# Three token attentions: which engine subtracts the largest scores before the exponential

### What does this kernel compute?

```python
scores = jnp.einsum('bhqd,bhkd->bhqk', q, k) / np.sqrt(HEAD_DIM)   # + mask
attn = jax.nn.softmax(scores, axis=-1)       # exp(s - max) / sum
out = jnp.einsum('bhqk,bhkd->bhqd', attn, v)
```

### Which lines change?

For row tile 0, ACT takes the exponential straight from PSUM, in four instructions of one head each (128x64), with the negated maximum as bias. For row tile 1, PE adds the negated maxima to the bank with one more matmul (identity times the maxima, broadcast along the keys), and ACT takes the exponential from PSUM. For tiles 2 and 3, DVE subtracts as before, each right behind its own reduction. The scale of the scores moves into the queries. The copies of the turned tiles: DVE takes 0, 1 and 3, ACT takes 2. PE's order is now turn 0, turn 1, attend 0, turn 2, attend 1, turn 3, attend 2, attend 3. The warming matmuls behind the scores go from 4, 3 and 6 to 0, 0 and 2. In the first self-attention, the context is transposed into another bank, ahead of the residual matmul, and ACT copies it behind the exponentials.

```diff
-WARM_S0, WARM_S1, WARM_S2 = 4, 3, 6
+WARM_S2 = 2
...
-    def __init__(self, k, name, keys, values, scale):
-        self.k, self.keys, self.v, self.scale = k, keys, values, scale
-        names = "scores_done largest_ready shifted exp_done turned copied_even copied_odd values_done normed normed_turned"
-        (self.scores_done, self.largest_ready, self.shifted, self.exp_done, self.turned, self.copied_even, self.copied_odd, self.values_done, self.normed,
+    def __init__(self, k, name, keys, values):
+        self.k, self.keys, self.v = k, keys, values
+        names = "scores_done largest_ready lowered shifted exp_done turned copied_dve copied_act values_done normed normed_turned"
+        (self.scores_done, self.largest_ready, self.lowered, self.shifted, self.exp_done, self.turned, self.copied_dve, self.copied_act, self.values_done, self.normed,
          self.normed_turned) = (k.sem(f"{name}_{n}") for n in names.split())
         self.SC, self.TB = k.psum[:, 0:R, :], [k.psum[:, b, 0:P] for b in (4, 6)]
         self.ON = [k.psum[:, b, 0:P] for b in range(KC)]
...
                 for b in range(BC):
                     tok = slice(S * b, S * b + S)
                     last = nc.tensor.matmul(self.SC[tok, r, hh * P:(hh + 1) * P], k.qT[rows, hh, tok], self.keys[rows, hh, :, tok],
-                                            start=False, stop=True, skip_group_check=True)
+                                            start=False, stop=r != 1, skip_group_check=True)
             last.then_inc(self.scores_done, 1)
+
+    def lower(self, pe):
+
+        k, nc = self.k, self.k.nc
+        pe.wait_ge(self.largest_ready, 2)
+        nc.tensor.matmul(self.SC[:, 1, 0:4 * S].rearrange("p (h n) -> p h n", n=S), k.ident[:, :], k.rowmax[:, 1, :].unsqueeze(2).broadcast_to([P, 4, S]),
+                         start=False, stop=True, skip_group_check=True).then_inc(self.lowered, 1)
 
     def turn(self, pe, r):
         k, nc = self.k, self.k.nc
...
         k, nc = self.k, self.k.nc
         half = PAIRS // KC
 
-        pe.wait_ge(self.copied_odd if r % 2 else self.copied_even, r // 2 + 1)
+        pe.wait_ge(*((self.copied_dve, 1), (self.copied_dve, 2), (self.copied_act, 1), (self.copied_dve, 3))[r])
         for hh in range(2):
             for b in range(BC):
                 tok, pair = slice(S * b, S * b + S), 2 * r + hh
...
 
     def turn_and_attend(self, pe, operands=None):
 
+        self.lower(pe)
         self.turn(pe, 0)
         self.turn(pe, 1)
         if operands is not None:
             operands()
         self.attend(pe, 0)
+        self.turn(pe, 2)
+        self.attend(pe, 1)
+        self.turn(pe, 3)
         for r in range(2, R):
-            self.turn(pe, r)
-        for r in range(1, R):
             self.attend(pe, r)
         keep_warm(self.k, pe, WARM_STEP, bank=7)
 
...
 
 
 
+
+
+
     def exponentials(self, act):
         k, nc = self.k, self.k.nc
-
-        def copy(r):
-            act.wait_ge(self.turned, r + 1)
-            nc.scalar.activation(k.pT[:, r, :, :], self.SC[:, r, 0:2 * P].rearrange("p (h n) -> p h n", n=P), ACT.Copy).then_inc(self.copied_even, 1)
-
-        for r in range(R):
-            act.wait_ge(self.shifted, r + 1)
-            nc.scalar.activation(k.probs[:, r, :], k.probs[:, r, :], ACT.Exp, scale=self.scale).then_inc(self.exp_done, 1)
-            if r % 2:
-                copy(r - 1)
-
-
-
-    def shift(self, dve):
-
+        act.wait_ge(self.largest_ready, 1)
+        for h in range(4):
+            head = slice(S * h, S * h + S)
+            ins = nc.scalar.activation(k.probs[:, 0, head], self.SC[:, 0, head], ACT.Exp, bias=k.rowmax[:, 0, h:h + 1])
+        ins.then_inc(self.exp_done, 1)
+        act.wait_ge(self.lowered, 1)
+        nc.scalar.activation(k.probs[:, 1, :], self.SC[:, 1, 0:4 * S], ACT.Exp).then_inc(self.exp_done, 1)
+        for r in (2, 3):
+            act.wait_ge(self.shifted, r - 1)
+            nc.scalar.activation(k.probs[:, r, :], k.probs[:, r, :], ACT.Exp).then_inc(self.exp_done, 1)
+        act.wait_ge(self.turned, 3)
+        nc.scalar.activation(k.pT[:, 2, :, :], self.SC[:, 2, 0:2 * P].rearrange("p (h n) -> p h n", n=P), ACT.Copy).then_inc(self.copied_act, 1)
+
+    def largest(self, dve):
         k, nc = self.k, self.k.nc
         SC = self.SC[:, :, 0:4 * S].rearrange("p r (h n) -> p r h n", n=S)
-
-        def largest(r):
+        for r in range(R):
             dve.wait_ge(self.scores_done, r + 1)
-            nc.vector.tensor_reduce(k.rowmax[:, r, :], SC[:, r, :, :], AX.X, ALU.max).then_inc(self.largest_ready, 1)
-
-        largest(0)
-        for r in range(R):
-            if r + 1 < R:
-                largest(r + 1)
-            dve.wait_ge(self.largest_ready, r + 1)
-            nc.vector.tensor_tensor(k.probs[:, r, :].rearrange("p (h n) -> p h n", n=S), SC[:, r, :, :],
-                                    k.rowmax[:, r, :].unsqueeze(2).broadcast_to([P, 4, S]), ALU.subtract).then_inc(self.shifted, 1)
-
-    def copy_odd(self, dve):
-
+            nc.vector.tensor_reduce(k.rowmax[:, r, :], SC[:, r, :, :], AX.X, ALU.max, negate=True).then_inc(self.largest_ready, 1)
+            if r >= 2:
+                dve.wait_ge(self.largest_ready, r + 1)
+                nc.vector.tensor_tensor(k.probs[:, r, :].rearrange("p (h n) -> p h n", n=S), SC[:, r, :, :],
+                                        k.rowmax[:, r, :].unsqueeze(2).broadcast_to([P, 4, S]), ALU.add).then_inc(self.shifted, 1)
+
+    def copy_turned(self, dve):
         k, nc = self.k, self.k.nc
-        for r in range(1, R, 2):
+        for r in (0, 1, 3):
             dve.wait_ge(self.turned, r + 1)
-            nc.vector.tensor_copy(k.pT[:, r, :, :], self.SC[:, r, 0:2 * P].rearrange("p (h n) -> p h n", n=P)).then_inc(self.copied_odd, 1)
+            nc.vector.tensor_copy(k.pT[:, r, :, :], self.SC[:, r, 0:2 * P].rearrange("p (h n) -> p h n", n=P)).then_inc(self.copied_dve, 1)
 
...
-        add_residual(k, Y)
         if rotary:
             pe.wait_ge(i["ctx"], LOADS["ctx"])
-            turn_context(k, pe, KT[:, 0:D])
-        keep_warm(k, pe, WARM_S0 if rotary else WARM_S1, bank=5)
+            turn_context(k, pe, CT)
+        residual = add_residual(k, Y)
...
-            nc.scalar.activation(k.qT[:, :, :], KB[:, 0:D].rearrange("p (c n) -> p c n", n=P), ACT.Copy).then_inc(q_ready, 1)
+            nc.scalar.activation(k.qT[:, :, :], KB[:, 0:D].rearrange("p (c n) -> p c n", n=P), ACT.Copy, scale=float(HD) ** -0.5).then_inc(q_ready, 1)
...
-        if rotary:
-            copy_context(k, act, KT[:, 0:D])
         heads.exponentials(act)
+        if rotary:
+            copy_context(k, act, CT)
...
-        heads.shift(dve)
-        heads.copy_odd(dve)
+        heads.largest(dve)
+        heads.copy_turned(dve)
```

More of the change, by code:

```diff
@@ L143, in allocate @@
     k.kTm2, k.vblk2 = sb("kTm2", [P, KC, 2, P]), sb("vblk2", [P, BC, PAIRS, VC])
-    k.bkm1, k.bkm2, k.bq2 = sb("bkm1", [P, 2, KC]), sb("bkm2", [P, 2, KC]), sb("bq2", [P, KC])
+    k.bkm1, k.bkm2, k.bq = sb("bkm1", [P, 2, KC]), sb("bkm2", [P, 2, KC]), sb("bq", [P, 2, KC])
     k.xqT, k.oqT = sb("xqT", [P, KC, P], BF16), sb("oqT", [P, KC, P], BF16)
@@ L288, in add_residual @@
 def add_residual(k, bank):
-    k.nc.tensor.matmul(bank, k.ident[:, :], k.x[:, :], start=True, stop=False, skip_group_check=True)
+    return k.nc.tensor.matmul(bank, k.ident[:, :], k.x[:, :], start=True, stop=False, skip_group_check=True)
 def load_all(k, sp):
@@ L463, in self_attention @@
     nc = k.nc
-    heads = Heads(k, name, k.kTm, k.vblk, float(HD) ** -0.5)
+    heads = Heads(k, name, k.kTm, k.vblk)
     norm = TurnedNorm(k, name, heads.TB)
@@ L471, in self_attention @@
     KT, KB, QB, VB = (k.psum[:, b, :] for b in range(4, 8))
-    Y = QB[:, 0:D]
+    Y, CT = QB[:, 0:D], QB[:, D:2 * D]
     wv, wo = (k.w0v, k.w0o) if rotary else (k.w1v, k.w1o)
@@ L552, in tensor @@
             pe.wait_ge(residual_biased, 1)
-        add_residual(k, Y)
         if rotary:
             pe.wait_ge(i["ctx"], LOADS["ctx"])
-            turn_context(k, pe, KT[:, 0:D])
-        keep_warm(k, pe, WARM_S0 if rotary else WARM_S1, bank=5)
+            turn_context(k, pe, CT)
+        residual = add_residual(k, Y)
+        if rotary:
+            residual.then_inc(k.ctx_turned, 1)
         def operands():
@@ L563, in operands @@
                 pe.wait_ge(k.made, 3)
-                pe.wait_ge(k.ctxT_ready, 1)
         heads.turn_and_attend(pe, operands)
@@ L570, in tensor @@
             pe.wait_ge(i["w0o"], 16)
+            pe.wait_ge(k.ctxT_ready, 1)
         for kc in range(KC):
@@ L598, in scalar @@
             for c in range(KC):
-                ins = nc.scalar.activation(k.qT[:, c, :], KT[:, c * P:(c + 1) * P], ACT.Identity, bias=k.biascol[:, c:c + 1])
+                ins = nc.scalar.activation(k.qT[:, c, :], KT[:, c * P:(c + 1) * P], ACT.Identity, bias=k.bq[:, 0, c:c + 1], scale=float(HD) ** -0.5)
             ins.then_inc(q_ready, 1)
@@ L608, in scalar @@
         ins.then_inc(v_ready, 1)
```

(15 more changed lines are left out.)

### What does the profiler show before the change?

The page is one execution under the profiler, slowest core; times in us unless marked ns, Lnnn a source line. Parts: engine busy times, 40 slices in busy tenths (PEclk is TensorE's granted clock), DMA queues, the critical chain, the costliest instruction groups (busy, mean ns, idle before and its releaser), DMA issues.

```text
span 116.1 us, 2228 instructions; the slowest of 8 cores (114.4 to 116.1 us)
## 1 busy us (share of the span) xinstructions
PE 104.6 (90%) x841; PEld 72.6 (63%) x841; DVE 69.0 (59%) x206; ACT 52.5 (45%) x156; POOL 11.8 (10%) x30
## 2 busy tenths in 40 slices
PE   6988999889999999899988989989898899999960
PEld 2245566366666547799685837734544598999740
DVE  5446877789987957136645295576896384206310
ACT  5104747898896968743604663211701350220000
POOL 4201301790000002000001000100000100000000
PEclk9999999999999999999999999999999999999997
DMA  2899999999999940000000000000000000000001
GB/s 59 160 238 284 314 322 336 321 369 313 378 315 302 362 159 2 6 0 0 0 0 0 6 0 0 0 6 3 0 0 0 6 0 0 0 0 0 0 0 51
DMA packets 4508, 12.51 MB, mean 108 GB/s; under 512 B 1409, under 2 KB 2401, under 8 KB 3730
## 3 DMA queue, kind: packets, MB, share of 16 engines
q1 hardware_dynamic: 4498, 12.37, 34.0%
HBM read 12.23 MB, written 0.13 MB: 107 GB/s over the span
## 4 chain that ended last, share of the span: by engine, by line
PE 61%; issue 15%; DVE 12%; ACT 3%; DMA 3%; POOL 1%; SPq 1%; POOLq 1%; DVEq 0%; ACTq 0%
PE psum L1331 10%; PE psum L953 6%; PE psum L788 6%; PE psum L776 5%; PE psum L1353 5%; PE psum L796 4%; DMA ident<-c_ident_dram 3%; PE psum L997 3%; ACT xprob L843 3%; PE psum L385 2%; DVE rowmax L430 2%; PE psum L573 2%; PE psum L373 2%; PE psum L520 2%; PE psum L239 2%
## 5 line engine op out<-in xcount | busy, mean ns | idle before, releaser
L283 PE MATMUL psum<-one 128*128 128x512 bf16 x70 | 20.2, 417 | 0.9 <-POOL one L479 0.9
L843 ACT ACTIVATE xprob<-psum,negmax 128x256 f32<-128x256 f32 x32 | 14.9, 476 | 2.6 <-DVE negmax L891 2.2
L283 PEld LDWEIGHTS psum<-one 128*128 128x128 bf16 x70 | 7.1, 106 | 8.2 <-issue 2.7
L891 DVE TENSOR_REDUCE negmax<-psum 128x2 f32<-128x512 f32 x15 | 10.1, 683 | 1.9 <-PE psum L776 1.8
L788 PE MATMUL psum<-ident,xprob 128*128 128x128 f32 x64 | 9.5, 282 | 0.7 <-ACT xprob L843 0.7
L788 PEld LDWEIGHTS psum<-ident,xprob 128*128 128x128 f32 x64 | 6.8, 140 | 4.5 <-ACT xprob L843 2.3
L232 POOL TENSOR_TENSOR rstd<-moments,minushalf 128x1 f32<-128x1 f32 x5 | 3.0, 609 | 56.1 <-DVE moments L206 56.1
L776 PE MATMUL psum<-keys,xn 32*128 32x256 f32 x64 | 8.0, 400 | 0.3 <-ACT xprob L843 0.3
L872 DVE COPY xpT<-psum 128x512 f32<-128x512 f32 x12 | 8.1, 679 | 0.0
L430 DVE TENSOR_REDUCE rowmax<-psum 128x4 f32<-128x256 f32 x12 | 4.7, 415 | 3.7 <-PE psum L365 3.7
L1331 PE MATMUL psum<-xnT,wmg 128*128 128x128 f32 (+1 forms) x52 | 6.7, 280 | 0.0
(11 more groups left out here) (218 smaller groups left out, 184.6 us busy)
## 6 DMA issues: line engine op xcount, KB each, us to landing
wmg<-wmg_dram SPq DMA_DIRECT2D x1, 1632.0 KB, 12.4
wmu<-wmu_dram SPq DMA_DIRECT2D x1, 1632.0 KB, 17.8
wmd<-wmd_dram SPq DMA_DIRECT2D x1, 1536.0 KB, 19.4
wgate<-wgate_dram SPq DMA_DIRECT2D x1, 1024.0 KB, 9.6
wup<-wup_dram SPq DMA_DIRECT2D x1, 1024.0 KB, 13.0
wdown<-wdown_dram SPq DMA_DIRECT2D x1, 1024.0 KB, 14.8
raw<-raw_dram SPq DMA_DIRECT2D x1, 512.0 KB, 7.1
w1qk<-w1qk_dram SPq DMA_DIRECT2D x1, 512.0 KB, 14.8
```

Source lines behind the costliest of these rows:

```text
L283: k.nc.tensor.matmul(k.psum[:, bank, :], k.one[:, :].broadcast_to([P, P]), k.one[:, :].broadcast_to([P, 512]), start=True, stop=True)
L843: last = nc.scalar.activation(k.xprob[:, n % 4, qc, :], scores_of(n, qc), ACT.Exp, bias=k.negmax[:, n, qc:qc + 1], accum_out=k.xsum[:, qc, ...
L891: nc.vector.tensor_reduce(k.negmax[:, n, :], SB[:, n % R, :, :], AX.X, ALU.max, negate=True).then_inc(max_ready, 1)
```

### How long did it take before?

| what | us |
|---|---|
| time, median of 3 runs (lowest to highest) | 118.12 (118.02 to 118.15) |
| the profiled execution, its own time | 117.84 |
| its span, slowest core (core 3) | 116.1 |
| PE matmul busy | 104.6 (90%) |
| DVE busy | 69.0 (59%) |
| ACT busy | 52.5 (45%) |
| `rowmax` reductions (L430), 12 of 128x256 | 4.7 |
| exponentials (L417), 12 of 128x256 | 4.7 |
| granted clock of core 3, others | 0.994, 0.999 to 1.0 |

### What was expected?

VectorE and TensorE were taken to bound each token attention in turns. Losses of 0.28, 0.28 and 0.39 summed to 0.95, taken as 0.7, giving 118.8 us, range 118.0 to 119.3, with chance 0.63 for slower.

### What happened to the run time?

Run time went up by 0.86%.

| | before | with the change |
|---|---|---|
| time, median (lowest to highest) | 118.15 (118.02 to 118.23), 5 runs | 119.12 (118.79 to 119.57), 5 runs |
| ratio, 95% interval | | 1.0086 [1.0055, 1.0117] |
| the profiled execution | 117.84 | 119.22 |
| its span, slowest core | 116.1 (core 3) | 117.4 (core 5) |
| its spans, median of the 8 cores | 114.65 | 116.25 |

What follows compares the result with a forecast made beforehand.

Steps and rivals of the forecast that it cites:

- VectorE's two subtractions fewer don't bring the first attend forward: In the token attentions, copy 0 on VectorE runs from 69.0 to 69.4, so attend 0 starts at 69.45 against 69.55.
- The exponentials end 0.4 earlier, and this lead isn't used: In each attention the exponentials end some 0.4 earlier, but their turns stand behind attend 0, so the lead goes unused.
- Turn and attend alternating serialise the last copy: In TensorE's new order, copy 3 starts at 70.99 (before 70.60) and attend 3 ends at 71.78 against 71.50.
- The sum of 0.28, 0.28 and 0.39 us lost in the three attentions: Loss of 0.28 in each self-attention and 0.39 in the cross attention, where VectorE's chain follows copy 3; sum 0.95.
- Taking 0.7 and not 0.95: Over the three attentions, a loss of 0.7 instead of the summed 0.95, as the alternation estimate is least sure.
- Fewer warming matmuls and the moved context copy fill time in which nothing waits for them: Context copy moved behind the exponentials and fewer warming matmuls fill time in which nothing waits for them; no size given.

### Why was the prediction right, and which of its sizes were off?

The kernel was forecast at 118.8 us, slower, and took 119.12 against 118.15. The main cause is TensorE's new order. `turn` is the transpose of a row tile, which another engine then copies to SBUF, and `attend` the multiplication of that copy with the values; in the new order the turn of row tile 3 stands behind the attend of row tile 1. The copy of tile 3 then starts 4.37 us after the first reduction in the second self-attention, where before it was 3.80, and the last attend waits for it. All losses below are of one stretch in each attention, from the start of the first reduction of the largest scores to the start of the second reciprocal, on core 0 at a granted clock of 1.000. Undoing this order alone, with all else of the change kept, made the three stretches 0.52, 0.51 and 0.47 us shorter and brought the kernel from 119.12 to 117.31 us. The order put alone into the kernel before made them 0.50, 0.50 and 0.42 longer.

- *VectorE's two subtractions fewer don't bring the first attend forward, since copy 0 moved behind them.* The direction is right. I forecast attend 0 at 2.65 after the first reduction, 0.1 earlier than before; it came at 2.81, 0.06 later than before. The copy started at 2.25 (forecast 2.2), and attend 0 began 0.14 us after the copy's end in both self-attentions, where I had allowed 0.05. With copy 0 given back to ScalarE, attend 0 came at 2.55, and the three stretches were 0.90 us shorter in all. I had given this part no cost of its own; it was the second cause.
- *The exponentials end 0.4 earlier, and this lead isn't used.* Right for the change as made: they ended 2.79 after the first reduction, before 3.21. With the old order and copy 0 on ScalarE, part of the lead did come through, as attend 0 started at 2.55 and not at 2.75: 116.79 us, 0.60 us less in the three stretches than the kernel before.
- *Turn and attend alternating serialise the last copy.* Right, and the pitches held: attend 0.36 and turn 0.36 to 0.37 (forecast 0.34 and 0.37), turn to copy 0.47 (forecast 0.48). TensorE's instructions were taken as strictly in order; the Trainium skill, PSUM — Partial Sum Buffer, "Engine vs sequencer instructions", says that matmuls start and complete in program order, and the traces agree: turn 3, whose exponential had ended at 69.89, started at 71.00, behind attend 1 (70.64).
- *The sum of 0.28, 0.28 and 0.39 us lost in the three attentions.* This is the step that was mis-sized: core 0 lost 0.65, 0.57 and 0.52, 1.74 in all and not 0.95. Of the 0.29 that is missing in the second self-attention, 0.16 is the late attend 0, 0.02 the pitches up to the last copy, and 0.03 the copy's end to the last attend (0.06 instead of 0.03). The other 0.08 is the last term: I counted the last attend as 0.34, with 0.05 from its end to the reciprocal, but from its start to the reciprocal that waits for it there are 0.47 us. The 0.34 was a third of one row of 1.01 us with three attends, which is a mean. In the kernel before, too, the last of the three began at 71.08 and its reciprocal at 71.55, 0.47 later, and the two ahead of it took 0.30 each. VectorE's row of the kernel before:

```profile
71.55 0.21 DVE L453 RECIPROCAL rsum<-psum 128x8 f32<-128x8 f32 x1
```

- *Taking 0.7 and not 0.95, as each step could be smaller.* The steps were larger. That the time came out near the forecast is luck: the 1.7 us of longer spans was offset by 0.68 us outside them, as the time of a run less its longest span fell from 2.57 to 1.89 us (medians of 25 and of 5 runs). Without this the time would be some 119.8 us (an estimate, 118.15 and 1.7), above the 119.3 that the forecast gave as its upper end. No trace covers that part, and its cause wasn't found. The order and copy 0 don't account for it: the remainder was 1.77 to 2.12 in all 35 runs of the changed kernel and of its versions with the order, copy 0 or both put back, and 2.22 to 2.36 in three of four runs of the kernel before with the new order (1.74 in the fourth, where one core stood out). So the total was met by two errors that cancel.
- *Fewer warming matmuls and the moved context copy fill time in which nothing waits for them.* Wrong as a general statement for the matmuls. Cut alone from the kernel before, they left TensorE idle for 0.93 us in the second self-attention, and the kernel took 119.83 against 118.63 us. In the profiled execution the granted clock fell to its lower level of 1.2 GHz in the second self-attention or the cross attention on five of eight cores; the same idle time stood on the other three without a fall there. The Trainium skill, TensorE: Matmul & The Clock Gate, Part 1, gives idleness of the array as what brings it to 1.2 GHz; the traces agree for these five cores, and show that idle time of this length brings a fall only on some. In the changed kernel the granted clock was 1.000 on seven cores of the profiled execution and 0.983 on one, so this was at most a small part of its loss. The context copy wasn't tested by itself.

### What carries over to other kernels?

Here VectorE was relieved, and what that released stood behind other work in TensorE's queue. So before moving work, write the new order of each queue down and follow the last item, not only the first. In this tail of turn, copy and multiply, the last turn lost by standing behind the multiplies (0.42 to 0.52 us in each attention): its copy is what the end waits for, and the multiplies of the other tiles can run meanwhile. And price the last instruction of a chain from its start to its consumer, not by a row's time divided by its count. Last, compare the sum of the parts with the spans and not only with the total time, which can meet a forecast by chance.

### What did the runs show of the hardware?

- Four exponentials of 128x64 with a bias by partition took 0.31 us each and 0.93 us together, against 0.38 to 0.42 for one of 128x256. The Trainium skill, ScalarE: Activation LUTs, "What ACT_TABLE_LOAD costs", gives 280 ns + 0.833 ns per element with such a bias and an overlap of 93 ns; an estimate from it is 0.33 for one and 1.05 for four, and the measured 0.31 and 0.93 lie below.
- With the change, attend 0 began 0.14 us after the end of VectorE's copy 0 in the two self-attentions and 0.05 after it in the cross attention, where no further waits stand between the turns and the attend. The last attend, which has no such waits ahead of it either, began 0.06 after its copy in all three. That these waits are the reason wasn't tested.
- With the warming matmuls behind the scores cut from 4, 3 and 6 to 0, 0 and 2 in the kernel before, TensorE idled for 0.93 us before the first turn of the second self-attention on all eight cores. On three of them the granted clock then fell (on core 4 it was 0.50 from 72 to 76 us), on five it stayed at 1.000 up to 76 us. The same idle time was followed by a fall on some cores and by none on others.
- In the same execution two cores were granted 0.81 from 98 us to the end, with TensorE busy nearly all the time; the trace doesn't show why. On core 3 this was the only fall, and its span was 118.2 us against 115.1 and 115.6 on the two cores without any.
- The time of a run less its longest span isn't a constant of the machine: 1.75 to 3.24 us over 25 runs of the kernel before, 1.77 to 2.12 over 35 runs of the changed kernel and its three variants, 1.74 to 2.36 over 4 runs of the kernel before with the new order. Differences of half a per cent need both the spans and the times.
